# Rounding by four comparisons instead of one, and a single convolution buffer, in a retention plus BitNet FFN kernel

**Profiler page.** One profiled execution on the slowest core, in us unless ns is written; L12 is line 12 of the kernel. 1 busy time (PEld: TensorE's weight loads), 2 busy tenths in 40 slices (PEclk: granted clock), 3 DMA queues, 4 the chain that ended last, 5 costly groups with the idle time before them and its releaser, 6 DMA issues. The chain is left out here.

```text
span 10868.0 us, 68849 instructions; the slowest of 8 cores (10845.2 to 10868.0 us)
## 1 busy us (share of the span) xinstructions
PE 6604.5 (61%) x14779; PEld 1582.2 (15%) x14923; DVE 3047.1 (28%) x5835; ACT 1565.2 (14%) x2674; POOL 264.1 (2%) x427
## 2 busy tenths in 40 slices
PE   3777777777777776774234565565556556555654
PEld 0111111111111111111011111111111111111110
DVE  1121212121222222222441333333333333333334
ACT  0101111111111110110010112211111221111121
POOL 0000000000000000000000000000000000000000
DMA  4000000000000000001542000000000000000000
GB/s 78 12 12 6 12 12 12 6 12 12 12 6 12 12 12 8 10 12 47 152 114 71 8 0 8 8 8 8 8 8 0 8 8 8 8 8 8 0 8 8
DMA packets 125281, 208.14 MB, mean 19 GB/s; under 512 B 78210, under 2 KB 78402, under 8 KB 121794
## 3 DMA queue, kind: packets, MB, share of 16 engines
q1 hardware_dynamic: 107026, 119.75, 3.5%
q0 software_dynamic: 17904, 83.96, 3.0%
HBM read 170.10 MB, written 50.33 MB: 20 GB/s over the span
## 5 line engine op out<-in xcount | busy, mean ns | idle before, releaser
L370 PE MATMUL PS<-WBIG,ln 128*128 128x512 bf16 x3008 | 1822.1, 606 | 508.1 <-ACT QKS L505 172.4
L1526 PE MATMUL PS<-XQFM,WBIG 128*128 128x256 bf16 x4096 | 1606.4, 392 | 613.3 <-ACT HT L1540 252.3
L1428 PE MATMUL PS<-WBIG,ABQ 128*128 128x512 bf16 x2000 | 1211.4, 606 | 309.1 <-DVE ABQ L1401 119.4
L730 PE MATMUL PS<-WBIG,og 128*128 128x512 bf16 x992 | 600.8, 606 | 145.7 <-ACT og L716 67.1
L1526 PEld LDWEIGHTS PS<-XQFM,WBIG 128*128 128x128 bf16 x4096 | 424.5, 104 | 1793.5 <-issue 1793.5
L370 PEld LDWEIGHTS PS<-WBIG,ln 128*128 128x128 bf16 x3072 | 318.5, 104 | 2001.4 <-issue 2001.4
L1139 PE MATMUL PT<-IDENT,XQTM 128*128 128x128 bf16 x256 | 72.8, 284 | 801.3 <-DVE XQTM L1123 783.1
L738 DVE BATCH_NORM_STATS2 bn<-PS 128x6 f32<-128x512 f32 x32 | 22.4, 699 | 1712.1 <-PE PS L730 1712.1
L585 DVE TENSOR_TENSOR Ab<-PS,MASKB 128x256 bf16<-128x256 f32 x256 | 108.7, 424 | 1290.2 <-PE PS L572 1279.3
L1428 PEld LDWEIGHTS PS<-WBIG,ABQ 128*128 128x128 bf16 x2048 | 212.3, 104 | 1304.8 <-issue 1304.8
L1199 DVE SCALAR_TENSOR_TENSOR A0B<-HT,CW,A0B 128x256 f32<-128x256 bf16 x512 | 247.9, 484 | 517.7 <-ACT A0B L1194 515.1
(11 more groups left out here) (174 smaller groups left out, 5223.1 us busy)
## 6 DMA issues: line engine op xcount, KB each, us to landing
WSTG<-w POOLq DMA_DIRECT2D x64, 512.0 KB, 4.2
WSTG<-w POOLq DMA_DIRECT2D x16, 2048.0 KB, 9.6
xt<-x SPq DMA_DIRECT2D x32, 512.0 KB, 3.7
x1s<-xt SPq DMA_DIRECT2D x32, 512.0 KB, 2.6
X1T<-x1s SPq DMA_DIRECT2D x16, 1024.0 KB, 5.6
y<-X1T SPq DMA_DIRECT2D x16, 1024.0 KB, 4.1
ctab<-costab SPq DMA_DIRECT2D x32, 256.0 KB, 2.7
stab<-sintab SPq DMA_DIRECT2D x32, 256.0 KB, 3.0
```

Of the source, the lines that this page charges most:

```text
L370: coff=coff, lnb=lnb: t.matmul(slot(si), lnb[:, c * 128:(c + 1) * 128], Wsrc[:, c * wmul + coff:c * wmul + coff + 512], start=(c == 0), st ...
L730: wms2 = p.op("T", lambda t, si=si, c=c, g_i=g_i: t.matmul(slot(si), og[:, c * 128:(c + 1) * 128], WO[:, c * 1024 + g_i * 512:c * 1024 + ( ...
L1428: g_i=g_i, st=st: t.matmul(slot(si), HQ[:, st + (c % 2) * 256 + jj2 * 128: st + (c % 2) * 256 + (jj2 + 1) * 128], W2T[:, c * 1024 + g_i * 512:
L1526: t.matmul(slot(si)[:, 0:256], W1T[:, c * 4096 + hfc * 128: c * 4096 + (hfc + 1) * 128], XQFM[:, c * 256:(c + 1) * 256], start=(c == 0), s ...
```

**Starting point.**

- median of 3 runs: 10858.4 us (10858.33 to 10859.58)
- profiled execution, its own time: 10869.5 us
- its span, slowest core: 10868.0 us
- spans of the 8 cores: 10845.2 to 10868.0 us
- granted TensorE clock: 1.00 on all cores
- TensorE matmul busy: 6604.5 us (61%)
- VectorE busy: 3047.1 us (28%)
- ScalarE busy: 1565.2 us (14%)

**Computes.**

```python
def act_quant(x):
    scale = 127.0 / jnp.clip(jnp.max(jnp.abs(x), axis=-1, keepdims=True), 1e-05)
    return jnp.clip(jnp.round(x * scale), -128, 127) / scale

h = bit_linear(x, w1)          # act_quant(x) @ weight_quant(w1).T
h = depthwise_conv1d(h.transpose(0, 2, 1), conv_w, conv_b)
h = jax.nn.silu(h.transpose(0, 2, 1))
return bit_linear(h, w2)
```

**Change tried.** The rounding used one comparison with 0 on the remainder, added to the converted integer. Now four comparisons, with -1, 0, 1 and 2, are counted in a bf16 tile CC (the tile XQTM under another name), then -2 and the integer are added into UU, and the result is copied or scaled to bf16: nine steps where there were five. The first comparison waits for the last reader of XQTM. The convolution's buffer A0B becomes one block of 256 columns instead of two.

```diff
-    A0B = s3_("A0B", (128, 2 * 256))
+    A0B = s3_("A0B", (128, 256))
+    CC = XQTM
@@ emit_quant
-            for step in range(5):
+            for step in range(9):
...
                     elif step == 3:
-                        p.op("V", lambda v, uu=uu, ia=ia:
-                             v.scalar_tensor_tensor(
-                                 ia, uu, 0.0, ia, op0=ALU.is_ge,
-                                 op1=ALU.add),
-                             reads=sl(st), writes=(("IA", st, st + 512),))
-                    else:
...
+                        p.op("V", lambda v, uu=uu, cc=cc:
+                             v.tensor_single_scalar(
+                                 cc, uu, -1.0, op=ALU.is_ge),
+                             reads=(("UU", st, st + 512),), writes=(lcc,),
+                             wait=xwl)
+                    elif step in (4, 5, 6):
+                        th = float(step - 4)
+                        p.op("V", lambda v, uu=uu, cc=cc, th=th:
+                             v.scalar_tensor_tensor(
+                                 cc, uu, th, cc, op0=ALU.is_ge,
+                                 op1=ALU.add),
+                             reads=(("UU", st, st + 512), lcc),
+                             writes=(lcc,))
+                    elif step == 7:
+                        p.op("V", lambda v, cc=cc, ia=ia, uu=uu:
+                             v.scalar_tensor_tensor(
+                                 uu, cc, -2.0, ia, op0=ALU.add,
+                                 op1=ALU.add),
+                             reads=(lcc, ("IA", st, st + 512)),
+                             writes=(("UU", st, st + 512),))
+                    else:
...
                                      v.tensor_scalar(
-                                         XQTM[:, st:st + 512], ia, -1.0,
-                                         stats[:, so + 7:so + 8],
-                                         op0=ALU.add, op1=ALU.mult),
+                                         XQTM[:, st:st + 512], uu,
+                                         stats[:, so + 7:so + 8], None,
+                                         op0=ALU.mult),
@@ emit_conv_group
-            s4 = c % 2
-            a0 = A0B[:, s4 * 256:(s4 + 1) * 256]
-            l0 = ("A0B", s4 * 256, (s4 + 1) * 256)
+            a0 = A0B[:, 0:256]
+            l0 = ("A0B", 0, 256)
...
-            if c >= 2:
-                swl.append(add2_ms[c - 2])
+            if c >= 1:
+                swl.append(add2_ms[c - 1])
@@ emit_mm2_out: steps 3 to 7 as in emit_quant, then
-                                         v.tensor_scalar(
-                                             HQ[:, st:st + 512], ia, -1.0,
-                                             None, op0=ALU.add),
-                                         reads=(lia,), writes=(lhq,),
+                                         v.tensor_copy(
+                                             HQ[:, st:st + 512], uu),
+                                         reads=(luu,), writes=(lhq,),
```

More of the change, by code:

```diff
@@ L1089, in emit_quant @@
                     ia = IA[:, st:st + 512]
+                    cc = CC[:, st:st + 512]
+                    lcc = ("XQTM", st, st + 512)
                     if step == 0:
@@ L1121, in emit_quant @@
                                 xwl = [xq_evs[prev_key]]
-                        xq_ms = p.op("V", lambda v, ia=ia, st=st, so=so:
+                        p.op("V", lambda v, uu=uu, cc=cc:
[19 more added lines that the diff above has]
+                    else:
+                        xq_ms = p.op("V", lambda v, uu=uu, st=st, so=so:
                                      v.tensor_scalar(
-                                         XQTM[:, st:st + 512], ia, -1.0,
-                                         stats[:, so + 7:so + 8],
-                                         op0=ALU.add, op1=ALU.mult),
-                                     reads=(("IA", st, st + 512),
+                                         XQTM[:, st:st + 512], uu,
+                                         stats[:, so + 7:so + 8], None,
+                                         op0=ALU.mult),
+                                     reads=(("UU", st, st + 512),
                                             ("stats", so + 7, so + 8)),
                                      writes=(("XQTM", st, st + 512),),
-                                     wait=xwl, inc=(sp_ == 1))
+                                     inc=(sp_ == 1))
             ln3f_free[0] = xq_ms
@@ L1392, in emit_mm2_out @@
                     elif step == 3:
-                        p.op("V", lambda v, uu=uu, ia=ia:
+                        cwl = None
+                        if pr == 0 and (n + 1, 1) in xq_evs:
+                            cwl = [xq_evs[(n + 1, 1)]]
+                        p.op("V", lambda v, uu=uu, cc=cc:
+                             v.tensor_single_scalar(
+                                 cc, uu, -1.0, op=ALU.is_ge),
+                             reads=(luu,), writes=(lcc,), wait=cwl)
+                    elif step in (4, 5, 6):
+                        th = float(step - 4)
+                        p.op("V", lambda v, uu=uu, cc=cc, th=th:
                              v.scalar_tensor_tensor(
-                                 ia, uu, 0.0, ia, op0=ALU.is_ge,
+                                 cc, uu, th, cc, op0=ALU.is_ge,
                                  op1=ALU.add),
-                             reads=(luu, lia), writes=(lia,))
+                             reads=(luu, lcc), writes=(lcc,))
+                    elif step == 7:
+                        p.op("V", lambda v, cc=cc, ia=ia, uu=uu:
+                             v.scalar_tensor_tensor(
+                                 uu, cc, -2.0, ia, op0=ALU.add,
+                                 op1=ALU.add),
+                             reads=(lcc, lia), writes=(luu,))
                     else:
                         hwl = [mm_last[pr - 2]] if pr >= 2 else None
-                        hq_ms[pr] = p.op("V", lambda v, ia=ia, st=st:
-                                         v.tensor_scalar(
-                                             HQ[:, st:st + 512], ia, -1.0,
-                                             None, op0=ALU.add),
-                                         reads=(lia,), writes=(lhq,),
+                        hq_ms[pr] = p.op("V", lambda v, uu=uu, st=st:
+                                         v.tensor_copy(
+                                             HQ[:, st:st + 512], uu),
+                                         reads=(luu,), writes=(lhq,),
                                          wait=hwl, inc=True)
```

**Effect.** The edit cost 3.3% of the run time.

| | before | after |
|---|---|---|
| median | 10858.4 us | 11215.5 us (11214.6 to 11217.7, 8 runs) |
| ratio to before, 95% interval | | 1.0329 (1.0318 to 1.0340) |
| span of the profiled execution | 10868.0 us | 11210.6 us |
| VectorE busy | 3047.1 us | 3802.1 us |
| ScalarE busy | 1565.2 us | 1614.6 us |

The kernel became 357 us slower; 11220 was forecast. VectorE works 755 us more, twice what the kernel lost, so more than half of the new rounding work is hidden. TensorE does the same work; the question is where it waits longer.

A forecast was written before the change was run, and what follows sets the result against it. VectorE's rounding, exposed twice per window where TensorE waits, and the convolution chain through ScalarE and VectorE were taken to bound the change: 158 + 79 + 22 + 102 = 361 us on 10858, about 11220 us; range 11130 to 11320.

The forecast's parts named there:

- Token quantization: TensorE has nothing to do until XQTM is written; 4.95 us more per chain, 32 chains, 158 us.
- Head of the second matmul: Second matmul cannot start before the first two HQ blocks are written; 4.95 us more, 16 chains, 79 us.
- Rest of the second matmul: Inside the second matmul, after the head: 0.2 us on each of 112 later pairs, 22 us.
- the slack of 5 us: VectorE's waiting for TensorE inside the second matmul, some 5 us; claimed to absorb the added rounding but be used up.
- the two HQ writes and the hand-over: Second matmul, per pair: they bring VectorE's chain from 9.9 us to about 11.2, against TensorE's 11.0.
- The 80 us that the prediction allowed: Later pairs of the second matmul: 80 us in place of 22 if new forms are a little dearer than their neighbours.
- Convolution: One A0B buffer puts a drain on ScalarE and one on VectorE: 0.2 us per 512 blocks, 102 us, between 50 and 150.
- The rival: Added steps run in VectorE's idle time, all 256 blocks hidden under TensorE, drains free: about 10858 us; same given 0.01.

**Why the prediction was right.**

The direction, the range and the time held (11220 us forecast, 11215.5 measured, 357 over before). The forecast added four terms. Two came out within 5 us, the convolution's was 13 us too small, and that for the rest of the second matmul two to four times too large. The main cause of the loss is VectorE's longer rounding in the two places where TensorE has nothing else to do. With these two put back to five steps, each in a run of its own, the kernel was 154.0 and 74.6 us faster, 229 us together. Behind it come the drains that a single convolution buffer brings, 115 us.

**Token quantization, forecast 158 us.** Right. The chain from the layer norm's scale to the quantized tile is VectorE's alone; it became 4.94 us longer, twice in each of 16 windows. With this part alone put back to five steps the kernel was 154.0 us nearer to the kernel before. The durations held because the new operations are forms that the kernel had: the added scalar_tensor_tensor took 689 ns (forecast from 688), the comparison against a constant 424 ns (forecast from 423), and a mixed bf16 input changed nothing. The Trainium skill, in "VectorE: DVE Perf Modes", section "Mode 2×_2P — use both read ports for one tensor", says that a single-source operation can use both read ports and give two results a cycle even in fp32, and that an fp32 tensor_tensor gives only one. By its clock of 0.96 GHz 512 columns would differ by an estimated 267 ns. The trace agrees: the fp32 tensor_tensor takes 688 ns and the copy of as many fp32 columns to int32 423, a difference of 265. The section does not name scalar_tensor_tensor; here it took as long as tensor_tensor.

**Head of the second matmul, forecast 79 us.** Right. Of the eight pairs of HQ blocks of a window TensorE waits for the first with nothing else to do. With that pair alone rounded in five steps 74.6 us came back, and TensorE's 16 waits there, 12.5 us each in the kernel after, are back at the length of before. The prediction had the matmul wait for both HQ blocks of the first pair. In the program its first matmul waits for the first of them only, but the second is written 0.33 us later and all added steps stand before both, so the term is the same.

**Rest of the second matmul, forecast 22 us.** Right that the slack of 5 us takes up nearly all of the addition, too large in size, and wrong on which engine is then the slower. The prediction put VectorE's chain for a pair at 11.2 us against TensorE's 11.0, and so 0.2 us on each of 112 pairs. Its rounding steps, 9.9 us, are exact (9.88). The term that was mis-sized is that of the two HQ writes and the hand-over, 1.3 us forecast and 0.95 measured. VectorE's chain is 10.83 us, the shorter one, and in most pairs it still waits 0.2 us for TensorE. What TensorE loses are 11 gaps of 4.6 us in all, eight of them behind a single hold-up of 0.43 us in VectorE, longer than the 0.2 us of slack. With pairs 2 to 8 of each window in five steps the kernel was 10.1 us faster, within an uncertainty larger than that, and TensorE's time on the second matmul 5.2 us shorter in the trace. So 528 us of VectorE's work were nearly free here, while the same steps in the head cost their full length. The 80 us that the prediction allowed if the new forms were dearer was worked out from no row; they were not dearer.

**Convolution, forecast 102 us.** Right in mechanism, a little short in size. The prediction put 0.2 us on each of 512 blocks. The step is 0.25 us, on the 448 blocks that directly follow another in a group of eight, 112 us; with two buffers back 114.7 us came back. That the drains are the cause is shown: two buffers with one drain on ScalarE and one on VectorE took 355.0 us more than before, against 357.1 with the single buffer.

The errors of the last two terms, 12 to 17 us too much and 13 too little, cancel. That is luck, and the time of the sum is closer than its terms. The four savings add up to 154.0 + 74.6 + 10.1 + 114.7 = 353.4 of 357.1 us, so within their uncertainty the parts do not act on each other.

**The rival, no change at 10858 us,** took the added steps to run in VectorE's idle time. That holds for seven of eight pairs in the second matmul and nowhere else. VectorE was 28% busy, but the average says nothing on the stretches in which the others wait for it.

**What to carry to other kernels.**

An added elementwise step cost its full length where its consumer had no other work (4.94 us a chain), and next to nothing where the consumer stayed the slower one (5 to 10 us for 528 us of work); find both kinds of stretch in the timeline and count the first. Look at a change of buffers for the drains or waits that it makes the program put in, not only for the overlap that it allows: here the second buffer let two operations of ScalarE overlap by 0.1 us and no more, since the next block starts behind the SiLU of the one before in ScalarE's program order, and was still worth 115 us. A stage that hides its work by 0.2 us is at its limit: hold-ups of 0.43 us already showed in TensorE's time, and a further step there would probably be paid nearly in full; that was not tried.

**What the runs showed of the hardware.**

- Two adjacent operations of VectorE on the two halves, without a drain between them, overlap by 0.09 us (two of 688 ns take 1.29 us); with a drain between steps the next starts 0.08 us behind the end of the one before. So a drain costs 0.17 us in such a chain. On ScalarE the distance from the start of a 0.42 us SiLU to that of the next operation was 0.32 us without and 0.50 with a drain.
- A drain costs something even on an engine that has been idle for over 1 us: VectorE started 0.16 us behind the end of ScalarE's scaling when a drain stood ahead of its operation, and 0.10 us without.
- A second wait on a semaphore that has already come, behind the drain, was not free: it was the only difference between two kernels of 389.9 and 355.0 us over before, 34.9 us for 448 blocks, 0.08 us each, and the trace shows VectorE's start 0.06 us later (0.82 against 0.76 us).
- VectorE's chain has rare hold-ups of 0.42 to 0.44 us with no releaser in the profile, also in the kernel before (one of 0.45 us at the head of a second matmul). Their cause is not shown.
